# Overflow pass of a mixture-of-experts layer: down product in four column groups, partial sums added by VectorE

## The diff under test

For the overflow pass alone: the down product is done in blocks of 32 tokens (`down_part`), the second block only for experts with more than 96 tokens. Four column groups hold two blocks of hidden channels times two halves of 256 output columns, so that two partial sums lie in different partitions of the bank. VectorE copies one of them to SBUF (`sgO`) and adds the other from PSUM into `yy`. The gate weight is multiplied into the hidden values in place of the down result (`mult_part`). ScalarE no longer scales the overflow result; it has no branches left and does the overflow's silu for each of the 64 experts. Waits by a register's value become waits on constants, so the branches that skip work raise the semaphores; TensorE waits for `o_ys` in every step. `hold(...)` is a wait by a register's value with an increment of a counter.

```diff
+                    pool.wait_ge(o_ys, e)
...
-            act.sem_inc(o_ys, 1)
...
-                    ov = act.snap(over[(e - 1) % 16], min_val=0, max_val=NX)
...
-                    with act.If(0 < ov):
-                        hold(act, "act", o_y, ov & UPTO)
-                        scale(1, bank[OV], (e - 1) % PLACES, (e - 1) % 2).then_inc(o_ys, 1)
                     act.wait_ge(s_y, e)
                     scale(0, bank[5], (e - 1) % PLACES, (e - 1) % 2).then_inc(s_ys, 1)
-                if e % PLACES == 0 and e < NX:
-                    if e == 0:
-                        act.wait_ge(s_flags, 1)
-                    act.load(over[e % 16:e % 16 + PLACES], vrow[:, e:e + PLACES])
                 if e < NX:
-                    w = act.snap(over[e % 16], min_val=0, max_val=NX)
-                    with act.If(0 < w):
-                        hold(act, "act", o_U, w & UPTO)
-                        act.activation(sgO, bank[OV][0:CAP, :], ACT.Silu).then_inc(o_sg, 1)
+                    act.wait_ge(o_U, e + 1)
+                    act.activation(sgO, bank[OV][0:CAP, :], ACT.Silu).then_inc(o_sg, 1)
                 if AFTER.get(e, ("", 0))[0] == "up":
...
-                for o in range(2):
+                for h in range(2):
+                    dve.tensor_reduce(gcol[64 * h:64 * h + 64, i, 0:1], look[0:CAP, 4:7], AX, ALU.add)
+                for q in range(2):
+                    rows = slice(CAP + PART * q, CAP + PART * q + PART)
                     for h in range(2):
-                        dve.tensor_reduce(gcol[64 * h:64 * h + 64, i, o:o + 1], look[64 * o:64 * o + 64, 4:7], AX, ALU.add)
+                        dve.tensor_reduce(gcol[CAP + PART * h:CAP + PART * h + PART, i, 1 + q:2 + q], look[rows, 4:7], AX, ALU.add)
...
+            def mult_part(i):
+                for q in range(2):
+                    cols = slice(q * HF, q * HF + HF)
+                    ins = dve.scalar_tensor_tensor(hO[:, q].rearrange("p (c j) -> p j c", c=2),
+                                                   bank[OV][CAP:CAP2, cols].rearrange("p (j c) -> p j c", c=2), gcol[CAP:CAP2, i, 1 + q:2 + q],
+                                                   sgO[:, cols].rearrange("p (j c) -> p j c", c=2), ALU.mult, ALU.mult)
+                return ins
+
+            def add_part(b):
+                for q in range(2):
+                    rows = slice(CAP + PART * q, CAP + PART * q + PART)
+                    for h in range(2):
+                        ins = dve.tensor_tensor(yy[rows, b, h * HF:h * HF + HF], bank[OV][PART * h:PART * h + PART, q * HF:q * HF + HF],
+                                                sgO[PART * h:PART * h + PART, q * HF:q * HF + HF], ALU.add)
+                return ins
...
-            for e in range(NX):
...
-                dve.wait_ge(s_sg, e + 1)
-                mult(0, bank[GU_BANK[e % 2]]).then_inc(s_h, 1)
-                ov = dve.snap(over[e % 16], min_val=0, max_val=NX)
-                with dve.If(0 < ov):
-                    hold(dve, "dve", o_sg, ov & UPTO)
-                    dve.tensor_tensor(hO.rearrange("p b (c j) -> p b j c", c=2), sgO.rearrange("p (b j c) -> p b j c", b=2, c=2),
-                                      bank[OV][CAP:CAP2, :].rearrange("p (b j c) -> p b j c", b=2, c=2), ALU.mult).then_inc(o_h, 1)
-                    hold(dve, "dve", o_hTp, ov & UPTO)
-                    dve.tensor_copy(hT[:, 1, :].rearrange("p (k b t) -> p b k t", k=DC, b=2),
-                                    bank[OV][:, 0:HF].rearrange("p (b k t) -> p b k t", k=DC, b=2)).then_inc(o_hT, 1)
+                if e < NX:
+                    dve.wait_ge(s_sg, e + 1)
+                    mult(0, bank[GU_BANK[e % 2]]).then_inc(s_h, 1)
+                if e >= 1:
+                    if e >= 3:
+                        dve.wait_ge(s_scat[(e - 1) % 2], 16 * ((e - 1) // 2))
+                    ov = dve.snap(over[(e - 1) % 16], min_val=0, max_val=NX)
+                    with dve.If(0 < ov):
+                        hold(dve, "dve", o_y, ov & UPTO)
+                        dve.tensor_copy(sgO, bank[OV][CAP:CAP2, :]).then_inc(o_half, 1)
+                        dve.wait_ge(o_half, e)
+                        add_part((e - 1) % 2).then_inc(o_ys, 1)
+                    with dve.Else():
+                        dve.sem_inc(o_half, 1)
+                        dve.sem_inc(o_ys, 1)
+                if e < NX:
+                    ov = dve.snap(over[e % 16], min_val=0, max_val=NX)
+                    with dve.If(0 < ov):
+                        dve.wait_ge(o_sg, e + 1)
+                        mult_part(e % PLACES).then_inc(o_h, 1)
+                        hold(dve, "dve", o_hTp, ov & UPTO)
+                        dve.tensor_copy(hT[:, 1, :].rearrange("p (k b t) -> p b k t", k=DC, b=2),
+                                        bank[OV][:, 0:HF].rearrange("p (b k t) -> p b k t", k=DC, b=2)).then_inc(o_hT, 1)
+                    with dve.Else():
+                        dve.wait_ge(o_sg, e + 1)
+                        dve.sem_inc(o_h, 1)
+                        dve.sem_inc(o_hT, 1)
...
+            def down_part(q, slot, out_bank):
+                for i in range(2):
+                    for a in range(2):
+                        k = 2 * a + i
+                        at = 128 * (k % 2) + 64 * (k // 2) + PART * q
+                        for h in range(2):
+                            row = 64 * a + PART * h
+                            ins = pe.matmul(out_bank[row:row + PART, q * HF:q * HF + HF], hT[:, 1, at:at + PART], dn[:, slot, k, h * HF:(h + 1) * HF],
+                                            start=(i == 0), stop=(i == 1), skip_group_check=True)
+                return ins
...
                 if e >= 1:
                     with pe.If(0 < ov):
-                        hold(pe, "pe", o_h, ov & UPTO)
+                        pe.wait_ge(o_h, e)
                         part_transpose(bank[OV]).then_inc(o_hTp, 1)
                 if e < NX:
                     pe.wait_ge(s_wu[slot], 16 * fill)
@@ -1964,8 +2002,10 @@
                 if e >= 1:
                     pe.wait_ge(s_wd[last], 16 * last_fill)
                     with pe.If(0 < ov):
-                        hold(pe, "pe", o_hT, ov & UPTO)
-                        down(1, last, bank[OV]).then_inc(o_y, 1)
+                        pe.wait_ge(o_hT, e)
+                        with pe.If(0 < ov2):
+                            down_part(1, last, bank[OV])
+                        down_part(0, last, bank[OV]).then_inc(o_y, 1)
                     pe.wait_ge(s_hT, e)
                     if e >= 2:
...
                     w = pe.snap(over[e % 16], min_val=0, max_val=NX)
                     w2 = pe.snap(over2[e % 16], min_val=0, max_val=1)
-                    with pe.If(0 < w2):
-                        hold(pe, "pe", o_ys, w & UPTO)
-                        gate_and_up_part(1, e % 2, slot, bank[OV])
+                    if e >= 1:
+                        pe.wait_ge(o_ys, e)
                     with pe.If(0 < w):
-                        hold(pe, "pe", o_ys, w & UPTO)
+                        with pe.If(0 < w2):
+                            gate_and_up_part(1, e % 2, slot, bank[OV])
                         gate_and_up_part(0, e % 2, slot, bank[OV]).then_inc(o_U, 1)
+                    with pe.Else():
+                        pe.sem_inc(o_U, 1)
```

More of the change, by code:

```diff
@@ L369, in gps_layer @@
         place = sb("place", [128, PLACES], I32)
-        gcol = sb("gcol", [128, PLACES, 2])
+        gcol = sb("gcol", [128, PLACES, 3])
         rows_of = sb("rows_of", [128, TT, LOOK], BF16)
@@ L425, in gps_layer @@
         o_y = sem("o_y")
+        o_half = sem("o_half")
         o_ys = sem("o_ys")
@@ L984, in _ @@
                 shared_silu(u)
-            over = [act.alloc_register(f"act_over{i}") for i in range(2 * PLACES)]
             GU_BANK, OV = (3, 4), 6
@@ L1509, in _ @@
             over = offs[0:2 * PLACES]
-            for e in range(NX):
-                if e % PLACES == 0:
+            for e in range(NX + 1):
+                if e % PLACES == 0 and e < NX:
                     dve.load(over[e % 16:e % 16 + PLACES], vrow[:, e:e + PLACES])
@@ L1941, in _ @@
                     ov = pe.snap(over[(e - 1) % 16], min_val=0, max_val=NX)
+                    ov2 = pe.snap(over2[(e - 1) % 16], min_val=0, max_val=1)
                     pe.wait_ge(s_h, e)
```

## What the kernel has to compute

```python
xn = layernorm(x)                                  # 625 rows of 512, fp32
x = x + gnn(xn, edge_attr, src, dst) + linear_attention(xn)
t = layernorm(x)
for e in range(2):  shared += silu(t @ sWg[e]) * (t @ sWu[e]) @ sWd[e]
top_w, top_i = top_k(softmax(t @ Wr), 6)           # 64 experts, weights normalized to sum 1
gate[token, top_i] = top_w
for e in range(64): routed += silu(t @ Wg[e]) * (t @ Wu[e]) @ Wd[e] * gate[:, e]
x = x + shared + routed + t
```

## The kernel as it stood

| what | value |
|---|---|
| time, median of 3 runs | 997.88 us (990.80 to 998.76) |
| profiled execution's own time | 998.62 us |
| its span in the profile | 996.6 us |
| TensorE busy (matmul) | 855.9 us, 86% |
| VectorE busy | 547.4 us, 55% |
| ScalarE busy | 255.0 us, 26% |
| HBM traffic over the span | 318 GB/s |

### One profiled run, no edit

How to read it: one execution, slowest core, us unless ns; L and a number is a source line. 1 busy time by engine, 2 the same in 40 slices (tenths; PEclk the granted TensorE clock), 3 DMA queues, 4 the chain that set the end, 5 groups by cost and what they waited for, 6 DMA issues and landing times. The chain is left out here.

```text
span 996.6 us, 21562 instructions
## 1 busy us (share of the span) xinstructions
PE 855.9 (86%) x7785; PEld 552.9 (55%) x7785; DVE 547.4 (55%) x1625; ACT 255.0 (26%) x573; POOL 285.0 (29%) x271
## 2 busy tenths in 40 slices
PE   1488896967665789999999989999999999999991
PEld 1244454634342776666565666667666765656660
DVE  7998999999799873333233323333334333333216
ACT  2112111222301222232223222332233222223231
POOL 5775444433001012222222322223222321222111
PEclk9798999989898889999999999999999999999997
DMA  8765687666489706989889999999988999999966
GB/s 280 255 188 195 210 273 238 189 196 191 137 236 405 276 16 242 343 340 391 331 290 360 373 396 406 364 354 400 385 317 298 399 407 377 371 368 368 400 257 249
DMA packets 76935, 300.76 MB, mean 302 GB/s; under 512 B 13730, under 2 KB 14119, under 8 KB 58548
## 3 DMA queue, kind: packets, MB, share of 16 engines
q1 hardware_dynamic: 57256, 254.21, 67.4%
q0 software_dynamic: 17280, 38.48, 11.7%
q10 hardware_dynamic: 2252, 6.06, 1.8%
HBM read 290.26 MB, written 26.62 MB: 318 GB/s over the span
## 5 line engine op out<-in xcount | busy, mean ns | idle before, releaser
L1871 PE MATMUL bank<-arena,low 128*64 128x256 f32 x2048 | 242.6, 386 | 1.8 <-issue 1.7
L1236 DVE TENSOR_TENSOR arena<-arena 128x288 f32 (+1 forms) x640 | 235.0, 442 | 13.3 <-POOL spare L715 3.9
L1871 PEld LDWEIGHTS bank<-arena,low 128*64 128x64 f32 x2048 | 141.0, 137 | 76.2 <-issue 15.0
L1712 PE MATMUL bank<-arena,multi 128*32 128x256 f32 x1584 | 119.7, 437 | 61.2 <-DVE arena L1236 61.2
L1896 PE MATMUL bank<-arena,low 128*64 128x256 f32 x1392 | 161.4, 379 | 2.7 <-issue 2.7
L756 POOL DMA_INDIRECT low<-xr_d,idx x64 | 90.2, 1409 | 242.2 <-DVE place L1467 181.7
L760 POOL DMA_INDIRECT y_d<-low,place x64 | 66.4, 1037 | 266.3 <-ACT low L1000 185.0
L1896 PEld LDWEIGHTS bank<-arena,low 128*64 128x64 f32 x1392 | 101.8, 137 | 51.6 <-issue 4.0
L1712 PEld LDWEIGHTS bank<-arena,multi 128*32 128x32 f32 x1584 | 60.7, 123 | 115.0 <-issue 48.6
L693 POOL DMA_INDIRECT arena<-xn_d,ssel x79 | 108.3, 1371 | 36.6 <-issue 22.3
L1000 ACT ACTIVATE low<-bank,gcol 64x256 f32<-64x256 f32 x174 | 81.6, 469 | 107.8 <-PE bank L1896 106.7
(11 more groups left out here) (220 smaller groups left out, 711.2 us busy)
## 6 DMA issues: line engine op xcount, KB each, us to landing
arena<-in_L_ffn_Wg_dram SPq DMA_DIRECT2D x64, 1024.0 KB, 9.1
arena<-in_L_ffn_Wu_dram SPq DMA_DIRECT2D x64, 1024.0 KB, 11.6
arena<-in_L_ffn_Wd_dram SPq DMA_DIRECT2D x64, 1024.0 KB, 8.8
arena<-in_edge_attr_dram SPq DMA_DIRECT2D x88, 256.0 KB, 4.7
arena<-y_d SPq DMA_DIRECT2D x5, 1250.0 KB, 6.6
sums_d<-arena ACTq DMA_DIRECT2D x18, 256.0 KB, 4.5
arena<-sums_d SPq DMA_DIRECT2D x4, 896.0 KB
arena<-in_L_mix_W_qkv_dram SPq DMA_DIRECT2D x2, 1024.0 KB, 18.6
```

What stands on the lines that cost most here:

```text
L1236: return dve.tensor_tensor(prod[:, buf, 0:n, EXT * p:EXT * p + EXT], x1[b][:, 0:n, bass.ds(i1, EXT)], x2[b][:, 0:n, bass.ds(i2, EXT)], ALU ...
L1712: ins = pe.matmul(bank[2 * b + c // 2][at:at + 32, 256 * (c % 2):256 * (c % 2) + 256], pair[:, pairs, i, 32 * s:32 * s + 32], prod[:, buf, ...
L1871: ins = pe.matmul(out_bank[64 * h:64 * h + 64, w * HF:(w + 1) * HF], xgT[:, b, k, 64 * o:64 * o + 64], gu[:, slot, w, k, h * HF:(h + 1) * HF],
```

## Forecast, written ahead of the run

The prediction took TensorE to bound the kernel in the expert loop. It summed +32 us of waits for bank 6 and -15 us of shorter down product to +17 us, so 1014 us, range 1001 to 1028.

## Measured

Slower: a run takes 4.9% more time than it did.

The changed kernel takes 1043.8 us (median of 10 runs, 1039.2 to 1046.9), the kernel before 995.0 us in the same comparison (990.8 to 999.0): a ratio of 1.049, 95% interval 1.047 to 1.052, so 49 us more. The forecast was 1014 us, between 1001 and 1028. The execution in the trace took 1048.2 us after and 998.6 us before, each some 4 us above its median. All of the loss lies in the expert loop: from the silu of the first expert to that of the last, 595.5 us before (376.13 to 971.59) and 646.1 us after (374.76 to 1020.88).

What follows compares the result with a forecast made beforehand.

Steps and rivals of the forecast that it cites:

- the right sign: Whole kernel: slower, +32 - 15 = +17 us; chance 0.75 for slower by over 1%.
- its wait: Expert loop: TensorE waits until VectorE has emptied bank 6, 1.4 us, 23 times, 32 us added.
- its saving: Overflow down product in blocks of 32 tokens: 0.87 us less for 17 experts, nothing for 6, 15 us.
- 1.2 us of standing: Overflow step: TensorE is through at 2.75 us and stands until VectorE releases bank 6 near 3.95 us.
- The restart: After bank 6 is released: about 0.2 us more until TensorE's emptied queue is filled behind the branch.
- the copy: VectorE emptying bank 6: a copy of 512 columns, about 0.69 us.
- the four additions: VectorE after the copy: 256 columns each, about 0.42 us apiece, slightly overlapped, 1.55 us.
- A block: Overflow down product: one block in four column groups takes about 0.95 us, where a whole down product takes 1.8.
- the removed register waits: Expert loop: taking them away is worth next to nothing, as TensorE ran without gaps.
- TensorE ran without gaps: Expert loop before the change: in an overflow step the next product starts as the last one ends.
- The rival named in the forecast: VectorE's copy and additions end inside the main down product: no wait, 15 us saved, 984 us; faster by over 1%: 0.06.

## Afterwards

### Why the prediction had the right sign and missed the size

The forecast was 1014 us, 17 us more than the 997 us it took for the kernel before; the kernel took 1043.8 us, 49 us more than the 995.0 us of the kernel before. The range, to 1028 us, was too low. The wait was foreseen. What failed is the sum: its wait was 8 us too small, its saving 7 us too large, and it put nothing for the falls of the clock (7 us) and for the pauses that skipped code brings (about 8 us more of pauses than before).

**Main cause, foreseen.** TensorE must wait until VectorE has emptied the one PSUM bank of the overflow, and behind each of the 23 overflow products VectorE's copy and four additions end after the main down product. With the split product put into a gate/up bank that is free at that time, and the wait moved to the next gate product, the kernel took 999.9 us: 44 of the 49 us are this wait and the clock falls that come with it. With only half of the copy and additions done it took 1015.2 us.

**Its size was too small.** The forecast took 1.2 us of standing and 0.2 us until the queue is filled again, 1.4 us for each of 23 overflow experts, 32 us. The trace shows 1.74 us each, 40.0 us. The restart was mis-sized: from the end of the last addition to the next matmul 0.54 us passed on average (0.28 to 0.84), and not 0.2, for which no run had given a number. With the wait moved straight ahead of its matmul, no branch between, 0.15 us passed. The standing until the last addition ended was 1.20 us on average, as forecast, but partly by luck, as both of its ends came later. Counted from the start of the overflow product, VectorE was through at 4.37 us on average in place of 3.95: the copy took 0.69 us as forecast, the four additions 1.71 and not 1.55, and in many steps a multiplication for the shared experts (0.37 us) stood ahead of the copy. TensorE was through at 3.17 us on average in place of 2.75, at 2.95 with one block and at 3.81 with two.

**What the shorter product saves was too large.** A saving of 0.87 us for each of 17 experts and nothing lost on 6 were forecast, 15 us. In steps that wait for nothing, the kernel with the free bank is 0.58 us shorter than before, and 0.29 us longer where the second block runs: 17 x 0.58 - 6 x 0.29 = 8 us. A block takes 1.00 us, not 0.95, and the products beside it lose up to 0.1 us each.

**Missing: the clock.** The forecast counted the stand and nothing behind it. TensorE's granted clock fell from 2.4 to 1.2 GHz five times in the loop, once in the kernel before, each time for 3.4 us and behind stands of TensorE of 1.4 to 3.1 us: four more falls of 1.7 us of lost work each, 7 us. Not every such stand brought a fall: behind two of 2.4 and 2.5 us there was none. In the kernel with the free bank and in the one that does half of the emptying it did not fall in the loop at all.

**Missing: skipped code.** The forecast put the removed register waits at next to nothing, and nothing in the runs speaks against it: with the old product back, emptied by VectorE in two copies, and the folded gate, the silu for each expert, the two-sided branches and the constant waits kept, the kernel took 997.5 us. But its reason, that TensorE ran without gaps, missed 10.5 us of pauses without a releaser in the loop of the kernel before, and it priced only code that runs. The second block's eight matmuls stand in each of 64 steps and run in 6. Eight matmuls that never run, added with a branch around them to the kernel before, cost 19.5 us (1011.2 against 991.8 us), and 24 of them 75.7 us (1067.5 us), some 17 us of this by more falls of the clock. The Trainium skill, in "Runtime: NRT & Kernel Launch", section "Instruction fetch mechanics", says that a taken branch to a target outside the instruction blocks at hand forces a transfer before the engine can go on; the trace of the changed kernel agrees, with a transfer of an instruction queue at 14 of 15 pauses without a releaser. What the skipped block costs in the changed kernel was not isolated. Two readings bound it. By the times, the kernel with the free bank should be 8 us shorter by its product, with 4.0 us of waits for VectorE left, and lose no clock; it is 5 us longer than before, so 9 us are open, 11 if the one clock fall of the kernel before is counted. By the traces, the pauses without a releaser in the loop grew from 10.5 us to 18.7 in the changed kernel and to 16.4 with the free bank, but only to 11.7 with the old product, where the second block's code is gone; the instruction queue moved 105 packets in the first two, 97 in the last and 99 before. So 6 to 8 us of the open part are such pauses, and the skipped block is the cause that was shown to exist; the remaining 1 to 5 us have no named cause, and the times are only sure to some 3 us.

The sum of what was measured, 40 of waits - 8 of product + 7 of clock + 8 of pauses, is 47 us, beside the measured 49; 2 us stay open.

**The rival named in the forecast**, copy and additions at half the estimated time and so no wait, did not come: each addition took 0.43 us for 256 columns on 32 partitions, about what a copy of 256 columns takes on 128 (0.42 us).

### What to carry to other kernels

Splitting a product over more column groups moves its sum to another engine; price that engine's whole chain until the bank is free, and ask which bank the next matmul writes, before counting what TensorE saves: the kernel with the same copies and additions was 44 us faster when the product went to a bank that nobody needed yet. Four additions over 32 partitions cost 1.71 us, where one instruction over 128 partitions and as many columns takes about 0.42. In unrolled code under branches, code that is rarely or never run can have a price in the steps that jump over it: 63 of 73 us with 24 dead matmuls.

### What the hardware showed that was not expected

- Code that never runs: eight matmuls in each of 64 steps made the kernel 2.1% slower (1.6 to 2.6), 24 made it 7.2% slower (6.4 to 7.9). The price rises faster than the amount (19.5 and 75.7 us), in part because TensorE's clock fell more often behind the pauses (37.5 us of the loop at the lower level with 24, 3.4 us before), and most of it falls on the steps that jump over the whole block.
- A pause for instructions need not stand at a branch: with 24 dead matmuls, 9 of 32 records of one product ran, then TensorE stood for 3.45 us.
- A wait costs more than the other engine's work: 0.54 us on average from the last addition to the next matmul where branches stood between, 0.15 us where none did, and at times 1.7 us of lost clock.
